# Masks of the maxima on VectorE, causal masks together per step, a fourth buffer of probabilities and larger groups of value products

**Profile.** One profiled execution on the slowest core, in us unless ns is written; L12 is line 12 of the kernel. 1 busy time (PEld: TensorE's weight loads), 2 busy tenths in 40 slices (PEclk: granted clock), 3 DMA queues, 4 the chain that ended last, 5 costly groups with the idle time before them and its releaser, 6 DMA issues.

```text
span 130.4 us, 2373 instructions; the slowest of 8 cores (127.0 to 130.4 us)
## 1 busy us (share of the span) xinstructions
PE 120.2 (92%) x820; PEld 84.8 (65%) x820; DVE 90.2 (69%) x219; ACT 80.3 (62%) x169; POOL 79.9 (61%) x82
## 2 busy tenths in 40 slices
PE   7958999999979999999999999999989999998970
PEld 2325776676555675546655556768579999998950
DVE  5558278886778277675566796767548579999923
ACT  4038495957287739425885444246659799975581
POOL 6003591497999299990788808419271499967800
PEclk9998699999999999999999999999999999999996
DMA  3789999544022300000000000000000000000001
GB/s 76 161 259 286 208 247 301 167 113 127 0 48 75 111 9 0 0 3 5 0 0 0 0 0 0 5 0 0 3 5 0 0 0 5 0 3 0 0 0 40
DMA packets 6463, 7.36 MB, mean 56 GB/s; under 512 B 364, under 2 KB 5548, under 8 KB 6452
## 3 DMA queue, kind: packets, MB, share of 16 engines
q1 hardware_dynamic: 6452, 7.22, 21.4%
HBM read 7.09 MB, written 0.13 MB: 55 GB/s over the span
## 4 chain that ended last, share of the span: by engine, by line
PE 61%; POOL 11%; DVE 9%; issue 6%; DMA 5%; ACT 4%; POOLq 1%; SPq 1%; DVEq 0%
POOL probs L532 11%; PE o_ps L890 11%; PE misc L788 8%; PE scores L838 8%; PE scores L834 7%; DMA xk_sb<-x_keys 5%; PE scores L1095 4%; PE misc L890 3%; PE misc L805 2%; PE misc L773 2%; DVE q_hi L1205 2%; DVE m_part L1183 2%; PE misc L938 2%; PE scores L841 2%; PE misc L791 2%
## 5 line engine op out<-in xcount | busy, mean ns | idle before, releaser
L419 POOL TENSOR_TENSOR psums<-psums,probs 128x512 f32<-128x512 f32 (+6 forms) x27 | 29.9, 1106 | 13.4 <-ACT probs L661 7.2
L1183 DVE TENSOR_REDUCE m_part<-misc 128x1 f32<-128x258 f32 (+5 forms) x56 | 25.3, 497 | 13.4 <-PE misc L791 11.9
L661 ACT ACTIVATE probs<-scores 128x512 f32<-128x512 f32 (+3 forms) x20 | 15.2, 768 | 12.6 <-PE scores L841 8.0
L532 POOL TENSOR_TENSOR probs<-probs,comb_wide 128x256 f32<-128x256 f32 x22 | 18.5, 875 | 6.7 <-ACT comb_wide L734 4.6
L834 PE MATMUL scores<-q_split,keys_both 128*128 128x512 f32 (+3 forms) x48 | 16.9, 383 | 0.0
L838 PE MATMUL scores<-q_hi,keys_both 128*128 128x512 f32 (+3 forms) x48 | 16.2, 360 | 0.6 <-DVE q_hi L1205 0.6
L467 POOL TENSOR_TENSOR wu_lo<-wu_raw,wu_hi 128x752 fp32r<-128x752 f32 x8 | 14.3, 1788 | 3.2 <-ACT wu_hi L576 3.2
L1396 DVE TENSOR_TENSOR q_split<-probs,q_hi 128x256 fp32r<-128x256 f32 (+1 forms) x24 | 14.9, 645 | 1.2 <-ACT q_hi L722 1.2
L788 PE MATMUL misc<-keys_both,q_split 128*128 128x258 f32 (+5 forms) x42 | 13.3, 387 | 0.2
L890 PE MATMUL o_ps<-probs,v_sb 128*64 128x256 f32 (+6 forms) x108 | 12.0, 352 | 0.0
L722 ACT ACTIVATE q_hi<-probs 128x256 fp32r<-128x256 f32 (+1 forms) x24 | 9.6, 418 | 3.0 <-POOL probs L532 3.0
(11 more groups left out here) (196 smaller groups left out, 267.4 us busy)
## 6 DMA issues: line engine op xcount, KB each, us to landing
wu_raw<-w_up SPq DMA_DIRECT2D x8, 376.0 KB, 5.5
wout_sb<-wout SPq DMA_DIRECT2D x1, 512.0 KB, 10.5
heads_out<-select SPq DMA_DIRECT2D x1, 504.0 KB
psums<-wq SPq DMA_DIRECT2D x1, 384.0 KB, 6.6
xk_sb<-x_keys SPq DMA_DIRECT2D x2, 128.0 KB, 2.9
xk_sb<-x_keys SPq DMA_DIRECT2D x1, 256.0 KB, 6.2
wide_sb<-wide_f SPq DMA_DIRECT2D x1, 136.5 KB, 6.4
psums<-wq SPq DMA_DIRECT2D x1, 128.0 KB, 6.4
```

Of the source, the lines that this page charges most:

```text
L419: eng.tensor_tensor(acc, acc, probs[:, step_no[s] % NPB, off:off + w], ALU.add).then_inc(summed, 1)
L532: pool.tensor_tensor(hidden[0:rows, i % NH, :], hidden[0:rows, i % NH, :], comb_wide[0:rows, gate, :], ALU.mult).then_inc(scaled, 1)
L661: done = act.activation(probs[:, step_no[s] % NPB, 0:total(parts) - first], step_cols(s)[:, first:total(parts)], ACT.Exp)
L1183: dve.tensor_reduce(m_part[:, g, slot:slot + 1], misc[:, use_no["max", q, i] % MB, 0:n], AX_X, ALU.max).then_inc(unit_max, 1)
```

**Starting point.**

- time, median of 3 executions: 131.83 us (130.56 to 132.41)
- the profiled execution's own time: 132.18 us
- span of its slowest core (core 7): 130.4 us
- spans of the 8 cores: 127.0 to 130.4 us
- TensorE busy: 120.2 us (92%)
- VectorE busy: 90.2 us (69%)
- ScalarE busy: 80.3 us (62%)
- GpSimd busy: 79.9 us (61%)

**Computes.**

```python
q = (ln(x) @ Wq).reshape(b, n, heads, 64).transpose(0, 2, 1, 3) * scale
kv = concatenate([null_kv, ln(x) @ Wkv], axis=1)
sim = einsum('bhid,bjd->bhij', q, kv)
sim = where(triu(ones((i, j)), k=j - i + 1), -max, sim)      # causal
out = einsum('bhij,bjd->bhid', softmax(sim), kv)
x = x + ln(merge_heads(out) @ Wout)
# then the top 2 of 8 experts and the shared expert:
x = x + ln(sum_e comb[:, e] * (silu(h @ w1[e]) * (h @ w3[e])) @ w2[e] + (silu(h @ sw1) * (h @ sw3)) @ sw2)   # h = ln(x)
```

**Patch.** The masked part of a maximum unit is no longer added by a matmul of the identity with the mask: VectorE adds the mask (now padded with zeros on its left, so that the mask tensor grows by 256 columns of bf16) and takes the maximum in one instruction, which writes the masked products back to their bank. The mask matmuls of a step's scores, same in number, stand together behind the step's products. Probabilities get a fourth buffer, in `xn`, which is idle then. The products with the values of the first quad's steps 2 to 5 are made in two groups of two and no longer singly; those of the middle quads in groups of three and two, at positions 2 and 4, where they were one, two and two, at positions 0, 2 and 4.

```diff
@@ -46,7 +46,7 @@
         ends = np.cumsum(sizes)
         return [(int(e) - n, int(e)) for e, n in zip(ends, sizes)]
 
-    return spans([p, 2 * dh, experts, 1, tiles]), spans([p, heads * group, p + 2, heads * tiles])
+    return spans([p, 2 * dh, experts, 1, tiles]), spans([p, heads * group, 3 * p + 2, heads * tiles])
 
 
 def gate_patterns(experts, hid):
@@ -108,11 +108,12 @@
         start.append(len(steps))
         place += range(len(listed))
         steps += [(q, parts) for parts in listed]
-    S, NPB, QB = len(steps), 3, 3
+    S, NPB, QB = len(steps), 4, 3
     start.append(S)
 
     LQ = start[QUADS - 1]
-    WEIGH_AT = [(0,), (), (1, 2), (), (3, 4)]
+    FIRST_WEIGH = [(), (), (), (2, 3), (), (4, 5)]
+    WEIGH_AT = [(), (), (0, 1, 2), (), (3, 4)]
     BLOCK_STEPS = 2
 
     def total(parts):
@@ -238,7 +239,7 @@
         v_sb, v_edge = sb("v_sb", [P, KB, DH]), sb("v_edge", [KB, DH])
         q_split = sb("q_split", [P, QB, COLS], F32R)
         q_hi = sb("q_hi", [P, 2, COLS], F32R)
-        probs = sb("probs", [P, NPB, COLS])
+        probs = sb("probs", [P, NPB - 1, COLS])
         probs_edge = sb("probs_edge", [KB, 2, KB * QH])
         psums = sb("psums", [P, 2, COLS])
 
@@ -280,7 +281,7 @@
             return early_pieces[:, NPC + i0:NPC + i1, :] if i1 <= BEHIND else keys_pieces[:, i0 - BEHIND:i1 - BEHIND, :]
 
 
-        NH, NHS = NPB * COLS // TOK, 2 * COLS // TOK
+        NH, NHS = (NPB - 1) * COLS // TOK, 2 * COLS // TOK
         hidden_hi, hidden_lo = [part[:, 0:2].rearrange("p q (c n) -> p (q c) n", n=TOK) for part in (q_hi, q_split)]
         down_sb = sb("down_sb", [P, TOK])
         silu_sb = xk_sb[:].rearrange("p t d -> p (t d)")[:, 0:3 * TOK].rearrange("p (i n) -> p i n", n=TOK)
@@ -340,6 +341,11 @@
         DOWN_BANK = o_ps[:, 0:TOK]
         END_BANKS = (DEN_LAST[:, 0:D], PROJ_BANKS[0][:, 0:D])
 
+        def probs_of(s):
+
+            n = step_no[s] % NPB
+            return probs[:, n, :] if n < NPB - 1 else xn[:].rearrange("p t d -> p (t d)")
+
         def step_cols(s):
             return scores[:, s % 2, :, :].rearrange("p b n -> p (b n)")
 
@@ -416,7 +422,7 @@
                 w = QH * (t1 - t0)
                 eng.wait_ge(summed, n) if n else None
                 acc = psums[:, q % 2, QH * t0:QH * t1]
-                eng.tensor_tensor(acc, acc, probs[:, step_no[s] % NPB, off:off + w], ALU.add).then_inc(summed, 1)
+                eng.tensor_tensor(acc, acc, probs_of(s)[:, off:off + w], ALU.add).then_inc(summed, 1)
                 off, n = off + w, n + 1
 
         @block.sync
@@ -658,7 +664,7 @@
                         old = slot_step[step_no[s] - NPB]
                         act.wait_ge(av_done, old + 1)
                         act.wait_ge(summed, sums_after[old])
-                    done = act.activation(probs[:, step_no[s] % NPB, 0:total(parts) - first],
+                    done = act.activation(probs_of(s)[:, 0:total(parts) - first],
                                           step_cols(s)[:, first:total(parts)], ACT.Exp)
                 done.then_inc(probs_ready, 1)
                 if edge_groups(s):
@@ -776,7 +782,7 @@
                 mm.then_inc(q_filled, 1)
 
             def maximum_unit(q, i):
-                g, c0, n, _, masked = units[i]
+                g, c0, n, _, _ = units[i]
                 queries_now = q_split[:, q % QB, :] if q else q_hi[:, 0, :]
                 if i == 0:
 
@@ -787,9 +793,6 @@
                 bank = take(("max", q, i))
                 mm = pe.matmul(bank[:, 0:n], queries_now[:, g * P:(g + 1) * P], k_hi[:, c0:c0 + n], start=True,
                                stop=True)
-                if masked:
-                    mm = pe.matmul(bank[:, n - P - 2:n], identb, maskn, start=False, stop=True,
-                                   skip_group_check=True)
                 mm.then_inc(unit_filled, 1)
 
             def turn_maxima(q, half=1):
@@ -835,11 +838,8 @@
                               skip_group_check=True)
 
                 def low(kb, dst, cols, masked, first):
-                    mm = pe.matmul(dst, k_lo[:, kb * P:(kb + 1) * P], q_hi[:, par, cols], start=False,
-                                   stop=True, skip_group_check=True)
-                    if masked:
-                        mm = pe.matmul(dst[:, 0:P], identb, maskt, start=False, stop=True, skip_group_check=True)
-                    return mm
+                    return pe.matmul(dst, k_lo[:, kb * P:(kb + 1) * P], q_hi[:, par, cols], start=False, stop=True,
+                                     skip_group_check=True)
 
                 second = any(t1 > P for _, _, t1 in parts)
                 if pos == 0 or s in (BLOCK_STEPS, LQ + BLOCK_STEPS):
@@ -860,6 +860,9 @@
                     for part in made:
                         high(*part)
                         mm = low(*part)
+                for _, dst, _, masked, _ in made:
+                    if masked:
+                        mm = pe.matmul(dst[:, 0:P], identb, maskt, start=False, stop=True, skip_group_check=True)
                 if edge_groups(s):
                     e0, e1 = (QH * g for g in edge_groups(s))
                     dst, last = step_cols(s)[0:KB, at:at + e1 - e0], slice(GQ * e0 + GQ - 1, GQ * e1, GQ)
@@ -885,7 +888,7 @@
                 off = 0
                 for kb, t0, t1 in parts:
                     w, dst = QH * (t1 - t0), slice(QH // 2 * t0, QH // 2 * t1)
-                    src = probs[:, step_no[s] % NPB, off:off + w] if kb else psums[:, q % 2, QH * t0:QH * t1]
+                    src = probs_of(s)[:, off:off + w] if kb else psums[:, q % 2, QH * t0:QH * t1]
                     for odd in range(2):
                         mm = pe.matmul(bank[odd * DH:(odd + 1) * DH, dst], v_sb[:, kb, :], parity_of(src, odd),
                                        start=kb == 0 and (t0 == 0 or q == QUADS - 1), stop=False, skip_group_check=True)
@@ -928,7 +931,7 @@
                     w = QH * (t1 - t0)
                     for odd in range(2):
                         pe.matmul(DEN_LAST[odd * DH:(odd + 1) * DH, QH // 2 * t0:QH // 2 * t1], key_scale[:],
-                                  parity_of(probs[:, step_no[S - 1] % NPB, off:off + w], odd), start=False, stop=True,
+                                  parity_of(probs_of(S - 1)[:, off:off + w], odd), start=False, stop=True,
                                   skip_group_check=True)
                     off += w
                 return denominators_of_edge(KB // 2, KB)
@@ -1025,8 +1028,8 @@
                     score(s + 1)
                 if not last:
                     make(q, pos, slice(0, 2))
-                for n in WEIGH_AT[pos] if 0 < q < QUADS - 1 else (pos,):
-                    if BLOCK_STEPS <= start[q] + n < S - 1:
+                for n in (pos,) if q == QUADS - 1 else WEIGH_AT[pos] if q else FIRST_WEIGH[pos]:
+                    if start[q] + n < S - 1:
                         weigh(start[q] + n)
                 if not last:
                     make(q, pos, slice(2, None))
@@ -1175,13 +1178,18 @@
                                       ALU.subtract).then_inc(q_low, 1)
 
             def maxima(q, i):
-                g, _, n, slot, _ = units[i]
+                g, _, n, slot, masked = units[i]
                 dve.wait_ge(unit_filled, U * q + i + 1)
                 if i == 0 and q:
 
                     dve.wait_ge(m_ready, q + 1)
-                dve.tensor_reduce(m_part[:, g, slot:slot + 1], misc[:, use_no["max", q, i] % MB, 0:n], AX_X, ALU.max
-                                  ).then_inc(unit_max, 1)
+                part, bank = m_part[:, g, slot:slot + 1], misc[:, use_no["max", q, i] % MB, 0:n]
+                if masked:
+                    dve.tensor_tensor_reduce(out=bank, in0=bank, in1=maskn[:, 3 * P + 2 - n:], scale=1.0,
+                                             scalar=LOWEST, op0=ALU.add, op1=ALU.max, accum_out=part
+                                             ).then_inc(unit_max, 1)
+                else:
+                    dve.tensor_reduce(part, bank, AX_X, ALU.max).then_inc(unit_max, 1)
 
             def whole_maxima(q, groups=slice(0, KB), n=U):
                 dve.wait_ge(unit_max, U * q + n)
@@ -1472,7 +1480,7 @@
 
         query = per * np.tile(np.arange(GQ), QH) + c
         mask_t = np.where(seen[:P, None] > query[None, :], MASKED, 0)
-        mask_n = np.where(seen[None, :] > query[:, None], MASKED, 0)
+        mask_n = np.concatenate([np.zeros((P, 2 * P)), np.where(seen[None, :] > query[:, None], MASKED, 0)], axis=1)
         mask_e = np.where((tile[-1] <= per * (GQ - 1) + c) & (np.repeat(np.eye(KB), QH, axis=1) > 0), 0, MASKED)
         order = (np.arange(0, N, P)[:, None] + tile).ravel()
         in_maps.append({
```

**Predicted.** TensorE was taken to bound the attention stage at full clock; -4.2 - 0.5 - 1.0 + 2.7 + 1.2 = -1.8 us, taken as -1.6, gave 131.8 - 1.6 = 130.2 us, 8 times in 10 between 128.0 and 132.8 us.

**Outcome.** The edit cost 2.5% of the run time.

The changed kernel takes 135.26 us (median of 4, 134.86 to 136.63) against 131.75 us of the kernel before, a ratio of 1.0254 (95% interval 1.0128 to 1.0381): slower, by about 2.5%, where 130.2 us was forecast; whether it is more than 2% the interval leaves open. Two of the four executions (135.47 and 136.63 us) fell in a slower state of the chip, and the ratio compares the other two, 134.86 and 135.06 us, with those of before. The profiled execution took 134.86 us, its slowest core (core 1) spans 133.1 us.

A forecast was written before the change was run, and what follows sets the result against it.

The forecast's parts named there:

- 4.2 us at most removed: Attention stage, TensorE: taking away the 32 masks of the maxima saves 32 x 0.13 = 4.2 us at most.
- 2.7 us lost to VectorE's pace: Maxima in bursts: VectorE takes 0.497 us each where TensorE would take 0.2 to 0.3, losing 2.7 of the 4.2 us.
- 0.5 us for masks together: Scores in the attention stage: masks put together in a step save perhaps 0.5 us.
- feared masked maximum of 0.8 us: VectorE: masked maximum takes 0.8 us, not 0.5, as it writes back; 9.6 us more VectorE time, 134 us in all.
- Four fewer turns from scores to values, 0.25 us each: TensorE in attention: four fewer turns from scores to values, at an estimated 0.25 us each, save 1 us.
- The wait for GpSimd at quad 2's denominators, 1.2 us: Quad 2: GpSimd's sums start later, need 10.0 to 10.4 us against about 9.0; TensorE waits about 1.2 us.

**Why the prediction was wrong.**

The main cause of the slowdown is the new order of the products with the values, not the masks. With both orders put back and all else of the change kept, the kernel took 130.70 us beside 132.58 us of the kernel before (ratio 0.9858, interval 0.9806 to 0.9911); with the order (and the fourth buffer it needs) alone it took 137.07 us (ratio 1.0331, 1.0273 to 1.039). The prediction failed in its sum of what the regrouping costs: it had one wait of 1.2 us, where the runs show two, of 1.79 us at the end of quad 0 and 2.45 us at quad 2's denominators, and a slower clock behind them. The regrouping leaves TensorE, which bounds this part, with nothing to do at two places, and its clock falls behind them.

- *Masks: 4.2 us at most removed, 2.7 us lost to VectorE's pace, 0.5 us for masks together, 2.0 us net.* The net held; no run separates its three terms (and 0.08 + 0.06 us a mask makes 4.5 us for 32, not the 4.2 that 0.13 us gives). With the order back the attention goes from 9.17 to 9.10 us in the first maxima, from 16.5 to 16.0 in quad 0, 17.3 to 16.5 in quad 1, 16.3 to 15.3 in quad 2 and 11.57 to 11.43 in the last stretch: 2.5 us in sum at full clock, of which the medians show 1.9 us. The feared masked maximum of 0.8 us takes 0.47.
- *Four fewer turns from scores to values, 0.25 us each.* The 0.25 us was a guess, and sized too high. With masks on TensorE the larger groups do save 0.2 us in each of quads 1 and 2 (17.3 to 17.1, 16.3 to 16.1); with the masks moved they save nothing there (16.5 and 16.6; 15.3 and 15.4 without and with larger groups), perhaps because the turn comes while VectorE paces the maxima anyway, which no run shows.
- *The wait for GpSimd at quad 2's denominators, 1.2 us.* The mechanism was right, the size was half. The first product did end 8.9 us ahead of where the denominators would have begun (66.67 and 75.53 us), forecast 9.0, but the sums took 11.1 us and not 10.0 to 10.4, because their late end ran into VectorE's work over SBUF: the last two pieces took 1.50 and 1.12 us where 1.27 and 0.26 stood before. The wait was 2.45 us. With VectorE's removal of the means moved away the edge sum was 0.26 us again and the wait 1.6 us; the 1.50 us stayed, beside the normalizing of the heads.
- *Missing from the sum: the end of quad 0.* The prediction looked at how the new order delays GpSimd and not at what each moved product had been covering. The product of step 4 (0.87 us) had run while TensorE waited for VectorE's last maximum of quad 1; moved behind the turn of the maxima, it left that wait at 1.79 us, up from 0.73. With only the first quad's order put back the wait was 0.98 us, so 0.8 us of the growth is the order's and 0.25 us the rest of the change's. The prediction had this at nothing.
- *Missing from the sum: the clock.* The forecast took it as 1.00 throughout. Behind the wait of 1.79 us the granted clock averaged 0.89 from 30 to 46 us on all eight cores; from 40 to 44 us on the slowest core it was 0.60, that is, mostly the lower level of 1.2 GHz. Behind the wait of 2.45 us the slowest core showed 0.88 from 74 to 88 us, and the seven others 1.00. With filler products in both waits the clock was 1.00 on all cores in both stretches, quad 0's stretch fell from 18.2 to 17.04 us, and the kernel took 133.69 us beside 132.19 (ratio 1.012, 1.0081 to 1.016, where the change has 1.0254, 1.0128 to 1.0381; the two intervals just overlap, the stretches do not). So the clock cost about 1.2 us in quad 0 on every core. In the last quad it cost 1.3 us on the slowest core: 12.8 us from the denominators of quad 2 to the last ones, where cores at 1.00 took 11.44.

The sum with the measured terms, for a core whose clock fell once: -0.1 for the first maxima, +1.7 in quad 0 (wait and clock, less 0.5 for the masks), -0.7, -0.9, +2.5 for the denominators, -0.1 after them, in all +2.4 us. The slowest core adds 0.4 us in quad 1, into which the lower clock reached (17.0 us, others 16.6), and 1.3 us for the second fall: +4.1 us. It began its maxima 1.3 us earlier than the slowest core of before (14.95 and 16.21 us), so the spans of the two profiled executions differ by 2.7 us only (130.4 and 133.1). In that execution the second fall decided little: a core without it, which began at 16.62 us, spans 132.9 us. The executions that the ratio compares differ by 3.3 us. The second of the changed kernel (135.06 us) shows a lower mean clock on its slowest core, 0.951 where the profiled one has 0.970; where it fell in it is not recorded, so the last 0.6 us stays open.

Of the two orders, the middle quads' is the dearer: with it alone put back the kernel was level with the one before (ratio 1.0015, 0.9976 to 1.0053), with the first quad's alone put back it stayed at 1.0173 (1.0116 to 1.023).

How GpSimd and VectorE stretch each other fits the Trainium skill, "SBUF — State Buffer", section "Who interferes with whom", which states that the pair of ports they share is an exclusive lock and that a VectorE instruction with two SBUF inputs contends with a GpSimd instruction that reads SBUF. The trace agrees: the instruction over `wout_sb`, begun at 75.52, ended at 77.80, 1.08 us behind GpSimd's piece that ended at 76.72, and it took 1.22 us alone before; the edge sum begun at 76.80 ended 0.12 us behind it.

The fall of the clock agrees in kind with the Trainium skill, "TensorE: Matmul & The Clock Gate", section "HAM oscillation — how this bites in real kernels", where waits between groups of matmuls bring the engine down to the lower clock and each return is paid again. Its example has waits of about 3 to 5 us; here one of 1.79 us was enough on all eight cores.

Not tried: the larger groups without the fourth buffer, so a cost of the buffer by itself isn't separated. The kernel with the order back has it and is faster than before, which bounds such a cost. Nor were the score masks put together, forecast to save 0.5 us, tried by themselves.

**What to carry to other kernels.**

Before work is moved on the engine that bounds the kernel, look at what it covers where it stands: a product that fills a wait is worth its place, and grouping it elsewhere saved at most 0.2 us a quad and uncovered a wait. Ask also which other engine's chain starts from the moved work; GpSimd's sums began 8.7 us ahead of the denominators that need them instead of 13.9 us, and at their end they met VectorE's removal of the means, which had run after them before. A wait of TensorE is to be priced as its length and the slower clock behind it: in quad 0 the order cost 1.1 us with the clock held at 1.00 (16.0 to 17.04 us), 0.8 us of it in the wait, and 1.2 us more for the clock (18.2 us).

**What the runs showed of the hardware.**

- A wait of 1.79 us lowered the granted clock behind it on all eight cores (0.89 over 30 to 46 us), one of 1.53 us in the same place (the order alone changed) on six of eight, and one of 0.98 us on none. The second wait was 2.44 to 2.46 us on every core of the changed kernel and lowered the clock on one of them; with the first quad's order put back it was as long and lowered it on all eight (0.88 or 0.89 over 74 to 88 us). The same wait has not always the same effect.
- The masks on VectorE come with a fall of the clock of their own. In the first 14 maxima TensorE waits in small pieces (0.16 and 0.30 us, where the mask products had filled the time; the kernel before has one of 0.23 us there), and from 16 to 20 us it was busy 3.50 to 3.82 of the 4 us on the cores of the changed kernel and of the one with the order back, where it was 3.77 to 4.00 us before. On four of the eight cores of the kernel with the order back the clock fell there, and the stretch took 10.3 to 10.7 us instead of 9.1. Over the profiled executions a stretch of more than 10 us was seen on 13 of 48 cores of the six kernels with the masks on VectorE, and on none of 16 of the two with the masks on TensorE, whose stretch took 7.9 to 9.2 us. Which of the small waits brings it, no run shows. Busy time of TensorE and its clock, core 1 of the kernel with the order back:

```profile
16.00:18.00 2.00, 1.81 (x15) 1.00 1.01 231
18.00:20.00 2.00, 1.70 (x6) 0.84 1.02 291
20.00:22.00 2.00, 2.00 (x11) 0.50 1.01 293
22.00:24.00 2.00, 1.83 (x10) 0.81 0.94 283
```

- A VectorE instruction of 0.42 us (`x_rest`) took 2.22 us beside a GpSimd instruction of 1.78 us, and a GpSimd sum of 0.26 us took 1.12 us behind a VectorE instruction: by these durations the one that began later waited for what was left of the other. The first of these began at 77.72 while the edge sum was still running, and was held through GpSimd's next instruction too (77.88 to 79.66).
